# Mamba layer: two additions moved into PSUM as identity matmuls, one drive moved from GpSimd to VectorE

**Profile.** The page is one execution under the profiler, slowest core; times in us unless marked ns, Lnnn a source line. Parts: engine busy times, 40 slices in busy tenths (PEclk is TensorE's granted clock), DMA queues, the critical chain, the costliest instruction groups (busy, mean ns, idle before and its releaser), DMA issues. The chain is left out here.

```text
span 1309.9 us, 14848 instructions
## 1 busy us (share of the span) xinstructions
PE 1121.7 (86%) x3680; PEld 592.4 (45%) x3680; DVE 1178.5 (90%) x1467; ACT 772.7 (59%) x1365; POOL 1151.3 (88%) x819
## 2 busy tenths in 40 slices
PE   5899999779688898988889889888888988987688
PEld 3676666657233343343333334334333333432366
DVE  4999999879289999999999999999999999899788
ACT  3544444377575756757566575765756657554295
POOL 5888878688189999999999999999999999999796
PEclk9999999979889998989989999998998999989989
DMA  5000000000040303113031130311303113030002
GB/s 179 1 1 0 0 0 0 1 1 2 33 188 39 129 0 130 77 54 130 1 129 77 54 129 0 129 69 62 130 0 129 74 56 129 1 129 0 1 33 97
DMA packets 14816, 78.37 MB, mean 60 GB/s; under 512 B 2848, under 2 KB 3616, under 8 KB 6432
## 3 DMA queue, kind: packets, MB, share of 16 engines
q1 hardware_dynamic: 14752, 77.70, 14.9%
HBM read 72.98 MB, written 4.72 MB: 59 GB/s over the span
## 5 line engine op out<-in xcount | busy, mean ns | idle before, releaser
L870 POOL TENSOR_TENSOR mamba_states<-mamba_states,mamba_b_all 128x1024 f32<-128x1024 f32 x256 | 597.9, 2362 | 31.8 <-DVE mamba_states L923 31.8
L923 DVE TENSOR_TENSOR_SCAN mamba_states<-mamba_decay,mamba_states 128x1024 f32<-128x1024 f32 x256 | 577.2, 2275 | 17.9 <-ACT mamba_decay L1149 17.9
L970 PE MATMUL mamba_ps_y<-mamba_states,ident 128*128 128x512 f32 x1024 | 498.6, 617 | 40.4 <-POOL mamba_states L870 40.3
L1149 ACT ACTIVATE mamba_decay<-mamba_delta,mamba_a_neg 128x510 f32<-128x510 f32 x512 | 331.1, 680 | 201.8 <-DVE mamba_states L923 199.4
L970 PEld LDWEIGHTS mamba_ps_y<-mamba_states,ident 128*128 128x128 f32 x1024 | 193.4, 196 | 304.9 <-issue 213.5
L913 DVE TENSOR_TENSOR mamba_states<-mamba_ps_dx,mamba_b_all 128x1024 f32<-128x1024 f32 x176 | 211.8, 1204 | 11.3 <-ACT mamba_ps_dx L1140 10.9
L864 POOL TENSOR_TENSOR mamba_states<-mamba_dx,mamba_b_all 128x1024 f32<-128x1024 f32 x80 | 188.9, 2361 | 0.2
L625 PE MATMUL att_ps_sum<-att_kv,att_triangle 128*128 128x288 f32 x512 | 142.5, 411 | 18.1 <-POOL att_kv L495 17.3
L495 POOL TENSOR_TENSOR att_kv<-att_qk,att_v_one 128x1152 f32<-128x1152 f32 x64 | 137.8, 2174 | 8.9 <-DVE att_qk L538 7.6
L625 PEld LDWEIGHTS att_ps_sum<-att_kv,att_triangle 128*128 128x128 f32 x512 | 91.6, 191 | 49.7 <-POOL att_kv L495 21.7
L970 PE MATMUL mamba_ps_y<-mamba_xc,mamba_d_diag 128*128 128x512 f32 x64 | 45.4, 798 | 70.4 <-DVE mamba_y_gated L931 70.4
(11 more groups left out here) (125 smaller groups left out, 1536.3 us busy)
## 6 DMA issues: line engine op xcount, KB each, us to landing
mamba_b_all<-b_rows SPq DMA_DIRECT2D x64, 1024.0 KB, 7.6
out_x<-x_res SPq DMA_DIRECT2D x16, 256.0 KB, 2.0
x_res<-in_x SPq DMA_DIRECT2D x1, 3584.0 KB, 13.2
x_res<-in_x SPq DMA_DIRECT2D x1, 512.0 KB, 3.6
conv_w<-in_conv_w SPq DMA_DIRECT2D x1, 512.0 KB, 4.7
b_rows<-mamba_b_t SPq DMA_DIRECT2D x16, 32.0 KB, 1.6
w_in<-in_W_in SPq DMA_DIRECT2D x1, 256.0 KB, 10.3
w_dt<-in_W_dt SPq DMA_DIRECT2D x1, 256.0 KB, 10.1
```

Of the source, the lines that this page charges most:

```text
L870: nc.gpsimd.tensor_tensor(states[:, k % NSC], states[:, k % NSC], b_all[:, ph % 2, GS * j:GS * (j + 1), :], ALU.mult).then_inc(read_out, 1)
L923: nc.vector.tensor_tensor_scan(flat, decay[:, k % ND].rearrange("p n s t -> p (n s t)"), flat, 0.0, ALU.mult, ALU.add).then_inc(scanned, 1)
L970: return nc.tensor.matmul(out, lhsT, rhs, start=start, stop=stop)
L1149: op = nc.scalar.activation(decay[:, k % ND, g, :, 1:SEQ], seqs(delta[:, ph % 2, h, :])[:, :, 1:SEQ], ACT.Exp, scale=a_neg[:, h, n:n + 1])
```

**Starting point.**

| what | value |
|---|---|
| median of 3 runs | 1309.82 us (1308.39 to 1310.59) |
| profiled execution: its own time, its span | 1311.65 us, 1309.9 us |
| VectorE busy | 1178.5 us, 90% |
| GpSimd busy | 1151.3 us, 88% |
| TensorE matmul busy | 1121.7 us, 86% |
| ScalarE busy | 772.7 us, 59% |
| mean granted TensorE clock | 0.955 |

**Computes.**

```python
xc, z = split(x @ W_in); xc = silu(conv1d(xc, conv_w) + conv_b)      # 256 channels
B_ssm = (xc @ W_xproj)[..., D_STATE:]                                 # 16 states
delta = softplus(xc @ W_dt + b_dt)
deltaA = exp(delta[..., None] * A);  dx = delta * xc
s = deltaA_t * s + dx_t[:, :, None] * B_t[:, None, :]                 # the scan, per t
y_t = einsum('bdn,bn->bd', s, B_t) + Dp * x_t
x = x + (y * silu(z)) @ W_out
```

**Modification.** The softplus is relu(v) + ln(1 + exp(-|v|)). Before, VectorE adds the two terms; now TensorE adds the second term to the bank that holds the first by an identity matmul, and ScalarE copies the sum to `delta`. In the same way an identity matmul of `x_res` opens the accumulation of the output projection, and ScalarE copies the bank to `x_res`. Step 4's drive goes from GpSimd to VectorE.

```diff
-    POOL_DRIVES = (0, 4, 7, 8, 15)
+    POOL_DRIVES = (0, 7, 8, 15)
 # VectorE
-            def take_delta(u, ph, h):
-                bank = (bank_b, bank_a)[h]
-                dve.wait_ge(dt_ln, DI * u + h + 1)
-                nc.vector.tensor_tensor(delta[:, ph % 2, h, :], bank[:], dt_ln1p[:, h, :],
-                                        ALU.add).then_inc(delta_ready, 1)
-            def add_out(u):
-                dve.wait_ge(out_ready, u + 1)
-                nc.vector.tensor_tensor(unit_cols(x_res, u), bank_b[:], unit_cols(x_res, u),
-                                        ALU.add).then_inc(x_ready, 1)
...
-                    if k == 7 and not last:
-                        take_delta(u + 1, (ph + 1) % 4, 0)
-                    if k == 9 and not last:
-                        take_delta(u + 1, (ph + 1) % 4, 1)
-                    if k == 10 and not first:
-                        add_out(u - 1)
 # TensorE
+            def sum_delta(u, h):
+                bank = (bank_b, bank_a)[h]
+                pe.wait_ge(dt_ln, DI * u + h + 1)
+                nc.tensor.matmul(bank[:], consts["ident"][:], dt_ln1p[:, h, :], start=False, stop=True,
+                                 skip_group_check=True).then_inc(delta_summed, 1)
...
             def project_out(u, ph, last):
                 pe.wait_ge(y_taken, DI * (u + 1))
                 pe.wait_ge(delta_ready, DI * NU if last else DI * (u + 2) + 1)
+                nc.tensor.matmul(bank_b[:], consts["ident"][:], unit_cols(x_res, u), start=True, stop=False,
+                                 skip_group_check=True)
                 for j in range(TU):
                     for h in range(DI):
-                        op = mm(bank_b[:, j * P:(j + 1) * P], y_gated[:, ph % 2, h, j * P:(j + 1) * P], w_out[:, h, :],
-                                h == 0, h == DI - 1)
+                        op = nc.tensor.matmul(bank_b[:, j * P:(j + 1) * P], y_gated[:, ph % 2, h, j * P:(j + 1) * P],
+                                              w_out[:, h, :], start=False, stop=h == DI - 1, skip_group_check=True)
...
                 for k in range(NI):
+                    if k == 7 and not last:
+                        sum_delta(u + 1, 0)
+                    if k == 9 and not last:
+                        sum_delta(u + 1, 1)
                     if k >= LAG:
                         reduce(u, ph, k - LAG)
 # ScalarE
-                after(act, delta_ready, DI * (u - 1) + h + 1)
+                after(act, delta_summed, DI * (u - 1) + h + 1)
...
+            def copy_delta(u, ph, h):
+                bank = (bank_b, bank_a)[h]
+                act.wait_ge(delta_summed, DI * u + h + 1)
+                nc.scalar.copy(delta[:, ph % 2, h, :], bank[:]).then_inc(delta_ready, 1)
+
+            def copy_out(u):
+                nc.scalar.activation(unit_cols(x_res, u), bank_b[:], ACT.Identity).then_inc(x_ready, 1)
...
                 for k in range(NI):
+                    if k == 11 and not first:
+                        act.wait_ge(out_ready, u)
                     if k + 1 < NI:
                         exps(u, ph, k + 1)
...
+                    if k == 7 and not last:
+                        copy_delta(u + 1, (ph + 1) % 4, 0)
+                    if k == 9 and not last:
+                        copy_delta(u + 1, (ph + 1) % 4, 1)
+                    if k == 11 and not first:
+                        copy_out(u - 1)
                     if k == 9 and is_unit(u + 2):
                         front.scalar_normalise(act, u + 2)
```

More of the change, by code:

```diff
@@ L818, in mamba_layer @@
         (xt_ready, z0_ready, z1_ready, z0_copied, z1_copied, c0_ready, c1_ready, xc_ready, gate_ready,
-         bm_ready, dt0_ready, dt1_ready, dt_abs, dt_relu, dt_exp, dt_ln, delta_ready, dx_ready, dx_copied,
+         bm_ready, dt0_ready, dt1_ready, dt_abs, dt_relu, dt_exp, dt_ln, delta_summed, delta_ready, dx_ready, dx_copied,
          y_taken, out_ready, x_ready) = (m.sem(n) for n in (
@@ L822, in mamba_layer @@
              "gate_ready", "bm_ready", "dt0_ready", "dt1_ready", "dt_abs", "dt_relu", "dt_exp", "dt_ln",
-             "delta_ready", "dx_ready", "dx_copied", "y_taken", "out_ready", "x_ready"))
+             "delta_summed", "delta_ready", "dx_ready", "dx_copied", "y_taken", "out_ready", "x_ready"))
         block = ctx.enter_context(nc.Block())
@@ L932, in take_y @@
                                         ALU.mult).then_inc(y_taken, 1)
-            def add_out(u):
-                dve.wait_ge(out_ready, u + 1)
-                nc.vector.tensor_tensor(unit_cols(x_res, u), bank_b[:], unit_cols(x_res, u),
-                                        ALU.add).then_inc(x_ready, 1)
-            take_delta(0, 0, 0)
-            take_delta(0, 0, 1)
             drive(0, 0, 1)
@@ L955, in body @@
                         front.vector_stats(dve, u + 2)
-                    if k == 7 and not last:
-                        take_delta(u + 1, (ph + 1) % 4, 0)
-                    if k == 9 and not last:
-                        take_delta(u + 1, (ph + 1) % 4, 1)
-                    if k == 10 and not first:
-                        add_out(u - 1)
             over_units(dve, body, 4)
             take_y(NU - 1, (NU - 1) % 4, 1)
-            add_out(NU - 1)
         @block.tensor
@@ L1039, in _ @@
             dt_matrix(0, 0, 1)
+            sum_delta(0, 0)
+            sum_delta(0, 1)
             transpose(1)
@@ L1161, in _ @@
             softplus_dt(0, 1)
+            copy_delta(0, 0, 0)
+            copy_delta(0, 0, 1)
             exps(0, 0, 0)
@@ L1197, in _ @@
             over_units(act, body, 4)
+            act.wait_ge(out_ready, NU)
+            copy_out(NU - 1)
 def load_later_weights(sp, ffn_w, mamba_w, d):
```

**Forecast.** The prediction took VectorE's scan chain to set the end, and GpSimd to set it indirectly through y; 1309.8 - 12.5 - 9 + 4 + 2 gave about 1294 us, with a range of 1280 to 1311 us.

**Effect.** The edit hardly moved the run time (+0.27%).

With the change the kernel takes 1313.33 us (median of 20 runs, 1311.63 to 1316.61) against 1310.09 us before (20 runs): ratio 1.0027, 95% interval 1.0021 to 1.0034. It is 0.3% slower, where 1.2% faster was predicted.

A forecast was written before the change was run, and what follows sets the result against it.

The forecast's parts named there:

- VectorE carries the chain and sets the end: Mamba units: VectorE loses three additions (1.98 us), gains a 1.20 us drive; 0.78 us less per unit, 12.5 us over 16.
- The 54.2 us that the prediction gives the unit: Mid-stage unit length, from 177 scans in 600 us at 16 scans a unit; VectorE idles some 2.6 us of it.
- Half of VectorE's wait for y goes: VectorE's 1.1 us wait per unit behind GpSimd's products: GpSimd loses a 2.36 us drive, half the wait goes, 9 us saved.
- TensorE takes three more products into its free tenth: TensorE gains three products of two instructions each, 2.4 us a unit, into its free tenth, with little on the path.
- ScalarE's copies hold up scans: Three copies, 1.7 us a unit, stand between the exponentials scans need and wait for TensorE: 4 us charged.
- The rival forecast: ScalarE waits at delta copies, exponentials come 1.5 us a unit late, 24 us against 12.5 saved: 1321 us; slower given 0.14.
- Start and end cost 2 us: At the start and end of the Mamba stage, sum and copy run in series: 2 us charged.

**Why the prediction was wrong.**

The main cause: the Mamba units run at the length of a closed chain, a ring, through three engines, and what the change took from VectorE's part of it, TensorE's clock took back in TensorE's part. The ring goes from VectorE's second take of y in a unit (its product of `ps_y` with the gate, which frees `ps_y`) to the end of the scan of step 10; from there through six GpSimd instructions to the product of step 12; and from there through TensorE's sums of steps 12 to 15 to the next second take. VectorE's part fell from 26.1 or 26.6 us to 24.9 us, GpSimd's stayed at 14.0 us, and TensorE's rose from 14.0 to 15.6 us, because its granted clock fell to 0.50 for 3.4 us at the start of that part, in every unit. The clock had fallen before too, at another point and at an estimated 0.4 us a unit; now it costs 1.57 us. Units that no fall lengthened took 54.2 us with VectorE's part as before and 53.0 us with it as after; the mean unit is 54.6 us before and after. With the wait in which the clock fell filled by two empty products (of a zero matrix, into `ps_y`) per unit, the kernel took 1291.85 us in place of 1313.33 us, at a granted clock of 1.00 in these units; with the same two products behind that wait it took 1335.46 us.

Point by point:

- *VectorE carries the chain and sets the end, so 0.78 us less work per unit is 12.5 us less time.* This step failed. VectorE sets only a part of the ring, and the balance of its work was the wrong sum: of the four pieces moved only the two softplus additions stand in that part (1.2 us a unit), the residual addition and the drive stand outside. With the drive alone put back on GpSimd the kernel took 1313.78 us, the same as with the change. (The 54.2 us that the prediction gives the unit come from counting whole scans in 600 us; from take to take it is 54.6 us.)
- *Half of VectorE's wait for y goes, 9 us, since GpSimd is relieved.* This failed. The wait rose from 12.2 to 36.3 us in 11 units. Before the change it was no wait of 1.1 us in each unit but five of 2.4 us: in the units in which the clock fell, VectorE was itself too late to wait. GpSimd's six instructions on the ring do not hold the drive that went, and take 14.0 us before and after, so its relief did not reach the sums that VectorE waits for.
- *TensorE takes three more products into its free tenth at no cost.* This is the step that lost the gain. TensorE had the time, 2.6 us a unit, but as part of a wait of 3.5 us at the first take of y, in which its clock used to fall in every second unit, at a cost of some 0.4 us a unit (estimated from units of 54.2 us that were free of it). With that wait down to 0.8 us the clock falls in the next long wait, 2.63 us ahead of the sum of step 12, which begins TensorE's part of the ring, and costs 1.57 us in every unit. That the three products take part in this was shown: three empty products per unit, put alone into the kernel before, brought the fall to step 12 in three of 13 units, each then 1.55 us longer. They did not bring it there in every unit; the rest is put down to VectorE's earlier take, and was not tried by itself.
- *ScalarE's copies hold up scans, 4 us.* They did not, although the copies waited 40 us for TensorE's sums in 11 units: VectorE's wait for the exponentials went from 12.7 us to nothing. Those 12.7 us stood behind the falls of the clock at the first take, where TensorE's transposes and then ScalarE came late, and went with them. The rival forecast, late exponentials and 1321 us, did not come true either.
- *Start and end cost 2 us.* This was about right: 1.7 us more to the first scan and 0.8 us more for the last output, with 1.4 us less in the last unit, which the prediction had not counted. With the first unit's additions back on VectorE the first scan came 1.4 us earlier and the kernel took 1313.12 us. As the steady units gave nothing, these few microseconds, the fall of the clock in unit 0 (1.1 us), and a difference of 0.8 us ahead of the stage, in instructions that the change does not touch, make the measured 1.0027.

Why the two means agree to 0.02 us stays open. The falls come 54.6 us apart after the change and, from unit 3 on, 109.2 us, two units, apart before it. With the three empty products in the kernel before, those at step 12 come 218.5 us, four units, apart, and the mean unit is 54.6 us there too, though its units without a loss take 54.2 us. It looks as if the falls hold the mean unit at one length, so that a little less work on the ring only makes them dearer; no run tested this.

The Trainium skill, "TensorE: Matmul & The Clock Gate", Part 1, says that the slow clock is TensorE's resting state and that activity lifts it. The rows around the sum of step 12 agree: 0.50 in the stretch that begins in the 2.63 us wait, 1.00 in the busy stretch behind it.

**What to carry to other kernels.**

Where several engines are each over 90% busy and none is full, look for the ring before counting work: follow one unit from a wait back to the same wait of the unit before, and write down which instructions lie on it; here a drive that lay outside it was worth nothing on either engine. A wait of TensorE is not free room: here work that filled one wait sent the fall of the clock into another, so see in the profile in which wait the clock falls and what stands right behind it. Two empty products in the wait ahead of the critical sum were worth 21.5 us here, more than the 16 us forecast for the whole change.

**What the runs showed of the hardware.**

The same wait of 2.63 us on TensorE, ahead of the same instruction, was followed by a granted clock of 1.00 in the kernel before (a sum of 1.98 us) and of 0.50 after the change (3.57 us). Before the change TensorE's wait at the first take of y was 3.5 us in every unit, and from unit 3 on the clock fell there only in every second. How long the engine has just waited is thus not enough to tell whether its clock falls. With a wait of 0.93 us ahead of the sum of step 12 it stayed at 1.00 in every one of the 13 units. With two empty products behind that sum the clock fell, in every second unit, 1.4 us after TensorE had resumed: a fall need not begin in the wait itself. And an engine busy for 278 of 300 us still lost 1.57 us a unit to its clock.
